# Graph 1's x split into y's tiles, the first T term by term, and the last scores in two halves of the queries

### What is the reference?

```python
def gnn(x, a, kernel):                       # layer 0
    t = einsum('bnm,bmf->bnf', a, x)
    return relu(einsum('bnf,fd->bnd', t, kernel)) * (any(x != 0, axis=-1))
def attention(x, adj, Wq, bq, Wk, bk, Wv, bv):   # layer 1
    q, k, v = x @ Wq.T + bq, x @ Wk.T + bk, x @ Wv.T + bv
    w = adj * exp(q @ k^T)
    return (w / w.sum(axis=2, keepdims=True)) @ v
x = layernorm(x + gnn(x, adj, W0))           # x: 16 graphs x 512 nodes x 256, adj: 16 x 512 x 512
x = layernorm(x + attention(x, adj, ...))
```

### What does the change do?

In the start: graph 1's x is loaded ahead of the weights and graph 1's adj ahead of the biases. VectorE, no longer ScalarE, writes the high part of graph 0's x. The first T takes its three terms one at a time as their inputs come, for blocks 0 to 2, with fewer idle products ahead of it. Graph 1's x is split into the tiles of y, not those of x, so that the split need not wait for the first T; it stands ahead of w0's split on ScalarE, and x_sum of graph 0 is all made later. In the end: the last graph's scores are made in two halves of 256 queries, the second half in the banks of V; exp, the product with adj and the splits follow in halves, then the attention of queries 0 and 1 and of 2 and 3. The last sums are written to r's tile, not u's, and the reciprocal, sum and statistics of each query block follow one another; GpSimd's last deviations wait for graph 14's normalisation. Two unused tiles put w0's parts after `ident` and 192 bytes further.

```diff
         wv_l = sbuf("wv_l", [P, CHUNKS, BANK], f32r)
-        w0_h = sbuf("w0_h", [P, CHUNKS, FEATURES], f32r)
-        w0_l = sbuf("w0_l", [P, CHUNKS, FEATURES], f32r)
         wqk_h = sbuf("wqk_h", [P, CHUNKS, FEATURES], f32r)
...
         ident = sbuf("ident", [P, P])
+        apart = sbuf("apart", [P, 48])
+        w0_h = sbuf("w0_h", [P, CHUNKS, FEATURES], f32r)
+        w0_l = sbuf("w0_l", [P, CHUNKS, FEATURES], f32r)
+        apart_rest = sbuf("apart_rest", [P, 80])
...
+        def sums(m):
+            return r if is_last(m) else u
+        def last_s_bank(half):
+            return (S_BANK, V_BANK)[half]
...
+        def x_parts(m):
+            if m == 1:
+                return tuple(y[:, :, :].rearrange("p c (k f) -> p (c k) f", k=2) for y in (y_h, y_l))
+            return x_h[:, :, :], x_l[:, :, :]
...
             sp.wait_ge(adj_in[0][0], 16)
+            load_x(1)
             for tile, dram, loaded in ((w0_f, w0, w0_in), (wk_f, wk, wk_in), (wq_f, wq_bq, wq_in)):
                 sp.dma_start(tile[:, :, :].rearrange("p k f -> p (k f)"), dram).then_inc(loaded, 16)
-            load_x(1)
+            for k in range(BLOCKS):
+                load_adj(1, k)
             sp.dma_start(bkr[:, :, :].rearrange("p k f -> p (k f)"), bk_rep).then_inc(bk_in, 16)
             sp.dma_start(bqr[:, :, :].rearrange("p k f -> p (k f)"), bq_rep).then_inc(bqr_in, 16)
-            for k in range(BLOCKS):
-                load_adj(1, k)
             sp.dma_start(ident[:, :], identity).then_inc(id_in, 16)
...
-            def add_to_t(f, k):
+            def make_last_scores(m):
+                reach(pe, yh_out, m, 2, 2)
+                reach(pe, yl_out, m, 2, 2)
+                for half in range(2):
+                    cols = slice(half * HALF, (half + 1) * HALF)
+                    if half == 1:
+                        reach(pe, vl_out, m, 2, 2)
+                    for k in range(BLOCKS):
+                        rows = slice(k * P, (k + 1) * P)
+                        for n, (st, mv, c) in enumerate(low_last(y_h, y_l, x1t_h, x1t_l)):
+                            last = nc.tensor.matmul(psum[:, last_s_bank(half)[k], cols], st[:, c, rows], mv[:, c, cols],
+                                                    start=(n == 0), stop=(n == 3 * CHUNKS - 1))
+                        last.then_inc(s_mm, 1)
+            def add_to_t(m, f, k, terms=range(3)):
                 cols = slice(f * P, (f + 1) * P)
-                for n, (st, mv) in enumerate(passes(x_h, x_l, adj_h, adj_l)):
+                for n in terms:
+                    st, mv = passes(*x_parts(m), adj_h, adj_l)[n]
                     last = nc.tensor.matmul(psum[:, T_BANK[f], :], st[:, k, cols], mv[:, k, :],
...
                 for k in range(BLOCKS):
+                    ahead = k < BLOCKS - 1
                     pe.wait_ge(x0h_out, k + 1)
+                    pe.wait_ge(adjh_out, k + 1)
+                    if ahead:
+                        for f in range(CHUNKS):
+                            add_to_t(0, f, k, (0,))
+                    pe.wait_ge(adj0l_out, k + 1)
+                    if ahead:
+                        for f in range(CHUNKS):
+                            add_to_t(0, f, k, (1,))
                     pe.wait_ge(x0l_out, k + 1)
-                    pe.wait_ge(adjh_out, k + 1)
-                    pe.wait_ge(adj0l_out, k + 1)
                     for f in range(CHUNKS):
-                        last = add_to_t(f, k)
-                        if k == BLOCKS - 1:
-                            last.then_inc(t_mm, 1)
+                        if ahead:
+                            add_to_t(0, f, k, (2,))
+                        else:
+                            add_to_t(0, f, k).then_inc(t_mm, 1)
...
                             reach(pe, adjl_out, m - 2, 4, k + 1)
-                    last = add_to_t(f, k)
+                    last = add_to_t(m, f, k)
                 last.then_inc(t_mm, 1)
...
+            def make_last_attention(m):
+                for half in range(2):
+                    if half == 0:
+                        reach(pe, vh_out, m, 2, 2)
+                        reach(pe, vl_out, m, 2, 2)
+                    reach(pe, exp_out, m, 4, half * BLOCKS + 2)
+                    for q, keys in ((2 * half, (0, 1)), (2 * half + 1, (0, 1)),
+                                    (2 * half, (2, 3)), (2 * half + 1, (2, 3))):
+                        for k in keys:
+                            reach(pe, wgth_out, m, 4, half * BLOCKS + k + 1)
+                            reach(pe, wgtl_out, m, 4, half * BLOCKS + k + 1)
+                            for n, (st, mv) in enumerate(passes(wgt_h, wgt_l, v_h, v_l)):
+                                last = nc.tensor.matmul(psum[:, Q_BANK[q], 0:VCOLS], st[:, k, q * P:(q + 1) * P],
+                                                        mv[:, k, :], start=(k == 0 and n == 0),
+                                                        stop=(k == BLOCKS - 1 and n == 2))
+                        if k == BLOCKS - 1:
+                            last.then_inc(q_mm, 1)
...
             keep_warm(19)
-            pe.wait_ge(x0h_out, 1)
-            keep_warm(4)
             pe.wait_ge(adjh_out, 1)
-            keep_warm(2)
+            keep_warm(1)
...
                     make_v(m)
-                    make_scores(m)
+                    if is_last(m):
+                        make_last_scores(m)
+                    else:
+                        make_scores(m)
                 if exists(m + 1) and not is_last(m + 1):
...
                     make_x1t(m + 1, 1)
-                if is_last(m) or is_last(m + 1):
+                if is_last(m):
+                    make_last_attention(m)
+                elif is_last(m + 1):
                     make_attention(m, range(BLOCKS), (0, 1))
...
                 reach_dma(act, x_in, m, earlier=(m + 1) % 2)
-                nc.scalar.activation(x_h[:, :, :], xin[:, m % 2], ACT.Copy).then_inc(xh_out, 1)
+                nc.scalar.activation(x_parts(m)[0], xin[:, m % 2], ACT.Copy).then_inc(xh_out, 1)
...
                 split_adj(0, k)
-                act.wait_ge(x0_in[k], 16)
-                nc.scalar.activation(x_h[:, k], xin[:, 0, k], ACT.Copy).then_inc(x0h_out, 1)
...
                 for k in (2 * pair, 2 * pair + 1):
-                    last = nc.scalar.activation(yout[:, m % 2, k, :], u[:, k, :], ACT.Identity,
+                    last = nc.scalar.activation(yout[:, m % 2, k, :], sums(m)[:, k, :], ACT.Identity,
                                                 bias=shift2[:, k:k + 1], scale=rstd2[:, k:k + 1])
...
                 if is_first(m + 2):
+                    split_x(m + 3)
                     act.wait_ge(w0_in, 16)
                     nc.scalar.activation(flat(w0_h), flat(w0_f), ACT.Copy).then_inc(w0h_out, 1)
-                    sum_x(m + 2, (0, 1))
                 if after:
...
                 if is_first(m + 1):
-                    split_x(m + 2)
                     for k in range(BLOCKS):
...
                                          ACT.Copy).then_inc(wqkh_out, 1)
-                    sum_x(m + 1, (2, 3))
+                    for k in range(BLOCKS):
+                        act.wait_ge(x0_in[k], 16)
+                    sum_x(m + 1)
                     act.wait_ge(wv_in, 16)
...
-                if now:
+                def split_half(half, k):
+                    cols = slice(half * HALF, (half + 1) * HALF)
+                    reach(act, wgt_out, m, 4, half * BLOCKS + k + 1)
+                    nc.scalar.activation(wgt_h[:, k, cols], wgt[:, k, cols], ACT.Copy).then_inc(wgth_out, 1)
+                if is_last(m):
+                    reach(act, c_out, m, 1, 1)
+                    for half in range(2):
+                        cols = slice(half * HALF, (half + 1) * HALF)
+                        for k in range(BLOCKS):
+                            reach(act, s_mm, m, 4, half * BLOCKS + k + 1)
+                            nc.scalar.activation(wgt[:, k, cols], psum[:, last_s_bank(half)[k], cols], ACT.Exp,
+                                                 bias=c_key[:, k:k + 1]).then_inc(exp_out, 1)
+                            if k:
+                                split_half(half, k - 1)
+                        split_half(half, BLOCKS - 1)
+                elif now:
                     reach(act, c_out, m, 1, 1)
...
                     reach(dve, rsum_out, m, 4, q + 1)
-                    nc.vector.scalar_tensor_tensor(u[:, q, :], psum[:, Q_BANK[q], 0:FEATURES], rsum[:, q:q + 1],
+                    nc.vector.scalar_tensor_tensor(sums(m)[:, q, :], psum[:, Q_BANK[q], 0:FEATURES], rsum[:, q:q + 1],
                                                    x1b[:, q, :], ALU.mult, ALU.add).then_inc(u_out, 1)
...
                     reach(dve, u_out, m, 4, q + 1)
-                    nc.vector.bn_stats(stats2[:, q, :], u[:, q, :])
+                    nc.vector.bn_stats(stats2[:, q, :], sums(m)[:, q, :])
...
```

(48 more changed lines are left out.)

### What did one profiled run look like?

The page is one execution under the profiler, slowest core; times in us unless marked ns, Lnnn a source line. Parts: engine busy times, 40 slices in busy tenths (PEclk is TensorE's granted clock), DMA queues, the critical chain, the costliest instruction groups (busy, mean ns, idle before and its releaser), DMA issues.

```text
span 435.8 us, 7502 instructions
## 1 busy us (share of the span) xinstructions
PE 426.2 (98%) x2669; PEld 385.3 (88%) x2669; DVE 346.2 (79%) x919; ACT 280.0 (64%) x565; POOL 192.9 (44%) x159
## 2 busy tenths in 40 slices
PE   7999999999999999999999999999999999999993
PEld 7889899898998989899898988989899898988993
DVE  3778698796968869698796969879698796969785
ACT  5585575767757586675767757586675767743662
POOL 3163364625536263454625436363454625432031
PEclk9999999999999999999999999999999999999998
DMA  7713106023060410406023060411505033010102
GB/s 244 273 50 99 48 2 184 11 67 127 2 193 2 119 76 32 162 0 193 3 68 127 0 195 2 143 52 48 147 0 194 0 76 119 2 50 0 51 0 96
DMA packets 15732, 35.47 MB, mean 81 GB/s; under 512 B 1744, under 2 KB 3024, under 8 KB 15696
## 3 DMA queue, kind: packets, MB, share of 16 engines
q1 hardware_dynamic: 15120, 34.48, 24.5%
q10 hardware_dynamic: 576, 0.52, 0.4%
HBM read 26.61 MB, written 8.39 MB: 80 GB/s over the span
## 4 chain that ended last, share of the span: by engine, by line
PE 95%; DVE 1%; DMA 1%; issue 1%; ACT 0%; DVEq 0%; POOLq 0%; POOL 0%; SPq 0%
PE psum L386 21%; PE psum L322 20%; PE psum L315 20%; PE psum L301 10%; PE psum L370 10%; PE psum L266 7%; PE psum L400 3%; PE psum L270 3%; DMA adj<-in_adj_t 1%; PE psum L247 0%; DVE y_l L716 0%; DVE r L644 0%; DVE stats L621 0%; DVE u L615 0%; PE psum L256 0%
## 5 line engine op out<-in xcount | busy, mean ns | idle before, releaser
L807 POOL TENSOR_TENSOR adj_l<-adj,adj_h 128x512 fp32r<-128x512 f32 x56 | 72.1, 1299 | 117.6 <-ACT adj_h L481 117.6
L386 PE MATMUL psum<-v_h,wgt_h 128*128 128x258 f32 x256 | 72.4, 283 | 0.0
L386 PE MATMUL psum<-v_l,wgt_h 128*128 128x258 f32 x256 | 72.3, 282 | 0.0
L386 PE MATMUL psum<-v_h,wgt_l 128*128 128x258 f32 x256 | 72.2, 282 | 0.0
L837 POOL TENSOR_TENSOR x1b<-x,bv 128x1024 f32<-128x1024 f32 x16 | 38.2, 2386 | 52.4 <-DVE u L615 51.2
L602 DVE TENSOR_TENSOR t_l<-psum,t_h 128x512 fp32r<-128x512 f32 x32 | 22.0, 690 | 46.9 <-ACT t_h L485 46.9
L560 ACT ACTIVATE wgt<-psum,c_key 128x512 f32<-128x512 f32 x64 | 43.7, 683 | 23.5 <-PE psum L315 23.3
L322 PE MATMUL psum<-adj_h,x_h 128*128 128x512 f32 x128 | 51.2, 400 | 0.1
L554 ACT ACTIVATE wgt_h<-wgt 128x512 fp32r<-128x512 f32 x64 | 40.2, 627 | 16.3 <-DVE wgt L748 16.3
L322 PE MATMUL psum<-adj_h,x_l 128*128 128x512 f32 x128 | 50.1, 391 | 0.0
L315 PE MATMUL psum<-x1t_l,y_h 128*128 128x512 f32 x128 | 50.0, 391 | 0.0
(11 more groups left out here) (89 smaller groups left out, 1132.3 us busy)
## 6 DMA issues: line engine op xcount, KB each, us to landing
adj<-in_adj_t SPq DMA_DIRECT2D x64, 256.0 KB, 5.3
xin<-in_x SPq DMA_DIRECT2D x15, 512.0 KB, 6.0
out<-yout SPq DMA_DIRECT2D x15, 512.0 KB, 2.9
xin<-in_x ACTq DMA_DIRECT2D x4, 128.0 KB, 5.9
wq_f<-in_wq_bq SPq DMA_DIRECT2D x1, 258.0 KB, 5.2
w_f<-in_w SPq DMA_DIRECT2D x1, 256.0 KB, 3.9
wk_f<-in_wk SPq DMA_DIRECT2D x1, 256.0 KB, 4.1
wv_f<-in_wv_t SPq DMA_DIRECT2D x1, 256.0 KB, 5.8
```

The source lines that it names most:

```text
L386: last = nc.tensor.matmul(psum[:, Q_BANK[q], 0:VCOLS], st[:, k, q * P:(q + 1) * P], mv[:, k, :], start=(k == 0 and n == 0), stop=(k == BLO ...
L807: nc.gpsimd.tensor_tensor(adj_l[:, k, :], adj[:, m % RING, k, :], as32(adj_h[:, k, :]), ALU.subtract).then_inc(adjl_out, 1)
```

### What were the times without the change?

| what | us |
|---|---|
| median of 3 runs | 437.22 |
| lowest to highest | 437.19 to 437.29 |
| the profiled execution's own time | 437.73 |
| its span in the profile | 435.8 |

### What was predicted before the run?

The prediction took TensorE to bound the kernel almost everywhere, with gains only at the two ends: 437.2 - 0.7 (start) - 1.05 (end) = 435.5 us, range 434.7 to 436.7 us.

### Did it help?

Change in run time: -0.45%.

The changed kernel takes 435.56 us, median of 7 runs (435.38 to 435.70), beside 437.27 us for the kernel before; the ratio is 0.9955, 95% interval 0.9942 to 0.9967, that is 1.4 to 2.5 us less. (0.9955 is the ratio of the means, in which one run of the kernel before at 439.01 us counts; the medians alone differ by 1.71 us.) The profiled execution took 435.70 us with a span of 433.7 us, 2.1 us less than the span before.

What follows compares the result with a forecast made beforehand.

Steps and rivals of the forecast that it cites:

- 0.7 us for the start: Start of the kernel: of about 1.2 us by which the first T ends sooner, 0.7 us was expected to survive.
- 1.05 us for the end: End of the kernel: 1.3 us saved after the last product, less 0.25 us for narrower scores, net 1.05 us.
- w0's address, priced at nothing: Place of w0's parts in SBUF: the prediction gave the change of address no effect on the time.
- the premise that only the two ends can gain: Whole span: TensorE bounds the kernel almost everywhere, so gain comes only where it starts late or others finish after it.
- a first T that ends 1.2 us sooner: Start: first term begins near 6.4 us, not 7.63, with x_h on VectorE and terms sent separately; T ends 1.2 us sooner.
- The weights landing late behind graph 1's x and holding the fold: Start, counter-case: wq lands 1.4 us later, near 13.0 us at worst; fold and O products held 1.5 us past the earlier start.
- Narrower scores cost 0.25 us: Last scores: 24 products become 48 of half the width, going from 5.47 to 5.72 us, 0.25 us added.
- held by ScalarE or VectorE: Last attention, counter-case: twice as many narrower operations on ScalarE and VectorE hold it by 0.7 us; whole counter-case about 438.3 us.
- After the last product 1.3 us won: Tail: with one query left, last product to statistics' end takes about 1.2 us, not 2.54 us, saving 1.3 us.

### Why the total was foreseen and its parts were not

The kernel went from 437.27 to 435.56 us, ratio 0.9955. Three causes of like size make it up: 192 bytes in the place of w0, an earlier split of graph 1's x, and a shorter tail. In the two profiled executions the spans differ by 2.10 us: 0.75 us from w0's address, 0.77 us at the start, 0.58 us net at the end; the medians differ by 1.71 us, so the parts, the start's above all, may be some tenths too large. The forecast of 435.5 us rested on 0.7 us for the start and 1.05 us for the end. That it came within 0.1 us was luck: an end too large and an address left out hid each other.

**w0's address, priced at nothing, and with it the premise that only the two ends can gain: missed.** w0 is the moving operand of the 24 O products of every graph. In the changed kernel they take 2.83 instead of 2.87 us, the whole turn 25.991 instead of 26.045 us, which over the 14 turns from graph 0's attention to graph 14's is 0.75 us. With w0 back at its old place, which also moves the tiles between by 4096 bytes, the turn took 26.042 us and the kernel 436.51 us (ratio 0.9972). With w0 behind the identity but 192 bytes lower, and every other tile unmoved, the turn took 26.042 us too and the kernel 436.48 us (0.9974). So the 192 bytes do it. Why the products come some 2 ns closer together is not known; no wait shows in the trace.

**The start, 0.7 us by a first T that ends 1.2 us sooner: the size was right, the mechanism failed.** T did begin 1.2 us sooner (6.40 against 7.63 us) and ended only 0.17 us sooner (13.18 against 13.35). Its end hangs on the last block, whose low part of x GpSimd finished at 11.43 us, where before it had finished at 10.99. VectorE's casts of x, new in the change, stand still while GpSimd subtracts (0.83 against 0.28 us) and push its next subtraction back. With this cast given back to ScalarE, GpSimd was done at 10.89 us, T ended at 12.64 us and the kernel took 435.25 us; the first block of adj also landed 0.38 us earlier in that trace, so the casts' share is some 0.2 to 0.5 us. With each block's products sent together, behind enough idle products, T ended at 12.91 us and the kernel took 435.70 us, so the order of the terms is not what wins. What won was not in the forecast: graph 1's x is split while the first T runs, so VectorE starts graph 0's sum at 17.43 instead of 18.52 us, the second half of x1 is ready in time, and the transposes take 0.87 instead of 1.39 us: 0.52 of the 0.77 us, with 0.17 from T. With this split alone moved back behind t the kernel took 436.31 us (0.9967) and the wait was there again.

**The weights landing late behind graph 1's x and holding the fold: did not come.** The fold began as T ended, in the changed kernel (13.18 us) and with the cast on ScalarE (12.64 us). wq was issued at 6.81 us and landed in 5.9 us, at 12.7 us, not at 13.0: its 1.1 us delay lay inside T.

**Narrower scores cost 0.25 us: right.** 0.26 us in the traces. The attention was not held by ScalarE or VectorE: from 404 us to the last product TensorE waited for nothing.

**After the last product 1.3 us won: mis-sized, 0.84 us.** The prediction let the last query's reciprocal follow the last product at once, 1.2 us to the end of its statistic. It was 1.75 us, from 427.37 to 429.12 us, against 2.54 before. VectorE was still on query 2: it waited 0.20 us for GpSimd's root for the shift of queries 0 and 1, then did the shift and query 2's statistic, and only at 427.99 us, 0.62 us behind the product, the reciprocal. With the end alone put back as before, the time from the last product to the end was 7.17 us again and the kernel took 436.37 us.

### What carries over to other kernels?

Where an engine is dense for the whole span, measure a fixed post in every turn: a gain of 0.05 us per turn shows in no row of the costliest groups, and here it was worth as much as the whole rewrite of the start. An early start of a stage is worth nothing where its last input comes no earlier; ask who makes that input, and whether a new neighbour slows it. In a tail, count what the engine still has in hand when the last product ends, not only the work that this product releases.

### What did the runs show of the hardware?

- TensorE products of 256 columns with a float32r moving operand came 119.6 ns apart (2.87 us / 24) with that operand at two places on a multiple of 512 bytes, and 117.9 ns (2.83 us / 24) with it 192 bytes beyond one. The weights (t) stood where they were. The place is not all that counts: at the quick one graph 0's 24 products took 2.74 or 2.75 us in three traces.
- A float32 cast of 128 x 256 on VectorE took 0.28 us with GpSimd idle and 0.83 us beside a GpSimd subtraction, ending 0.15 us after it. GpSimd's subtraction of 128 x 256 took 0.73 us where it began 0.12 us ahead of VectorE's subtraction of two tiles, which then took 1.17 us, and 1.12 us where it began 0.16 us behind one, which took 0.68.
- In one execution the first eight products of 512 columns after the idle ones came 0.43 us apart, where they come 0.23 us apart in the others' steady run, at a granted clock that reads 1.00; it was 0.7 us longer for it. Standing still for up to 0.9 us just ahead did not by itself bring this about.
